# Out-projection in half-width parts, a new opening of the MLP, an activation table loaded ahead, a reordered projection and a bias sum on TensorE, in a one-core adaLN block

## The chip, the cores and the metric

The kernel runs on one core of a Trainium2 chip. The metric is the device time of one execution in microseconds, lower is better; it is given as the median of several executions. Engines are called TensorE (PE in the profile, PEld for its weight loads), VectorE (DVE), ScalarE (ACT), GpSimd (POOL) and SyncE (SP, which here only issues transfers).

## The reference

`x` has 4 batch rows of 512 tokens with 256 features. All arithmetic is float32. Cut to what matters:

```python
mod = (silu(c) @ wmod).reshape(4, 6, 1, 256)       # sa, ca, ga, sb, cb, gb (ga, gb kept at least 0.25 from zero)
h = layernorm(x) * (1 + ca) + sa
x = x + ga * attention_layer(h)
h = layernorm(x) * (1 + cb) + sb
x = x + gb * expert_layer(h)

def attention_layer(x):                             # 32 heads of 8, blocks of 128 tokens, causal in a block
    q, k, v = split(rmsnorm(x, w1) @ w_qkv.T)       # q and k with rotary positions
    x = x + softmax(mask(q @ k.T / sqrt(8))) @ v @ w_o.T
    gate, value = split(rmsnorm(x, w2) @ w_up.T)    # 512 each
    return x + (silu(gate) * value) @ w_down.T

def expert_layer(x):                                # 704 hidden features, 8 experts of rank 16, top 2
    g, u = x @ Wg.T, x @ Wu.T
    out = silu(g) * u @ Wd.T
    for each expert e, with weight w_e (zero unless among the two best of softmax(x @ Wr.T)):
        hid = silu(g + 2 * x @ Ag[e].T @ Bg[e].T) * (u + 2 * x @ Au[e].T @ Bu[e].T)
        out = out + w_e * 2 * hid @ Ad[e].T @ Bd[e].T
    return out
```

## The kernel before

**Layout.** Features lie on the partitions, tokens along the free dimension: a batch row is two tiles (KT = 2) of 128 partitions by 512 tokens. PSUM is one tensor `bank` of eight banks, each 128 by 512 float32. Matmuls that feed a decision or a large sum are split: an operand is kept as a high part and a low part in a reduced format (`n_hi`, `n_lo`, `w_hi`, `w_lo`), and three matmuls (`w_lo` by `n_hi`, `w_hi` by `n_hi`, `w_hi` by `n_lo`) take the place of one (`normed`, L1425 to L1429; `project_v`, L1496 to L1498). Other matmuls are plain float32; the trace shows each as two pieces.

**Order.** Each engine has its own instruction list, written out by hand, with semaphore waits between them; a `Signal` counts per batch row. The four batch rows are written one after another (`row_steps` of each engine). Work for the next row is placed inside the current row: `ahead = 1` marks it. For a batch row TensorE's order is:

1. Attention in 8 units of 128 tokens and 16 heads. A unit has scores for the maximum (`scores_for_max`, L1533 the mask, L1561 the product), transposes of the maxima (`max_transposed`, L1569), shifted scores (`shifted_scores`, L1533 and L1595), which need GpSimd's spread queries (`spread_queries`, L578 and three of L581), and contexts (`contexts`, L1623), which need ScalarE's exponentials (L798 to L803). VectorE takes the maxima (`unit_max`, L1142) and divides (`normalise`, L1163 and L1165). The maxima for the units run two units ahead. In units 2 to 7 the next row's first norm (`front`) is worked in; at u == 7 TensorE takes the mean of its squares (`mean_squares`, L1456, 64 matmuls of one column).
2. The out-projection (L1656 to L1662): for kt = 0 and 1 it waits for the four units of that half of the heads, and makes both feature tiles over 512 tokens. VectorE adds the residual (L1193, `x1_ready`), ScalarE makes `n_hi` (L829) and the squares (L685), VectorE `n_lo` (L1198).
3. The MLP up-projection, four tiles m with a gate and a value part each (L1670 to L1685). In tile 0's gate part (`mlp_high`, `mlp_low`) TensorE waits for high and low parts of each feature tile in turn. Behind tile 0 come the 64 matmuls for the second mean square, behind tile 3 the spread of the next row's deviation (`spread_rstd`, L1465, eight small matmuls). Then the down-projection (L1695).
4. `front_projections`: the next row's query, key and value projections, interleaved with the second norm of this row (`rest`): mean, then `project_qk` 0 and 1, `swap` 0 (L1475, the rotary partner), the mean of squares, `project_qk` 2, the spread of the deviation, `project_v(0)`, `swap` 1, `project_v(1)`, `project_qk` 3, `swap` 2. VectorE's order beside it is `front_rope`: centre, sine product 0 (L1095), inverse (L1045), rotary sum 0 (L1101), scaling of the second norm (`scale`, L1051), low part 0 (L1106), sine product 1, sum 1, low part 1, the second norm's low parts (L1065). ScalarE's order beside it: copy 0, squares, copy 1 (L715), deviation (L691), high part 0 (`rope_high`, L719), copy 2, values 0 (L723), high part 1, values 1, and then, once the fourth projection is through, the second norm's high parts (L735). SyncE moves the high and low parts into the stacked score operands (`stack_tile`, L409, 12 transfers a tile), as soon as high part 0 is there.
5. The expert layer, 6 tiles in three variants (base, best expert, second). At its end VectorE multiplies the two experts' rank-16 products with their weights (L1366, k = 0 and 1) into `silu_out[0]` and `silu_out[1]`, adds the two (L1369), and TensorE multiplies the sum with `bd` (L1867), two matmuls which complete the output in banks 6 and 7. In between stand the first score matmuls of the next row. VectorE scales and adds (L1375), SyncE stores.

**Tables.** ScalarE's functions need a table; a change of table is an instruction of its own (`ACT_TABLE_LOAD`). `preload_act_table` places it by hand. For the exponential of a new row nothing is placed, so it stands ahead of L803.

**Modulation columns.** `mod_all` holds the six modulation vectors of all rows; `mod` (L1149) and `front_mod` (L1077) are copies of the current and the next row's columns, made by VectorE.

**Memory.** `tile_f` and `arena_r` are the same memory; the rotary results in `tile_f` 4 and 5 lie where the spread queries of unit 1 go.

## Time and profile before

| | us |
|---|---|
| median of three runs (675.08 to 676.12) | 676.1 |
| the profiled execution | 675.88 |
| its span | 674.0 |
| TensorE busy | 627.5 (93%) |
| VectorE busy | 408.1 (61%) |
| ScalarE busy | 316.1 (47%) |
| GpSimd busy | 196.5 (29%) |
| mean granted TensorE clock | 0.968 |

The span runs from the first to the last instruction; the rest of the execution's time lies around it. A busy time is a sum over the whole span, so it says which engine has no room, and not what a single stage waits for. For that one reads the timeline: start, duration, engine and line of each group of instructions, and in brackets how long the engine had been idle and who released it. TensorE's matmuls overlap, so the distance from start to start is the cost of one.

### The profile page before, as it was taken

To read this page: it belongs to the slowest core of one execution; us is meant where nothing else is said; L and a number is where in the kernel's file an instruction comes from. 1 tells how busy PE (TensorE), PEld (TensorE's weight loads), DVE (VectorE), ACT (ScalarE), POOL (GpSimd) and SP (SyncE) were. 2 spreads that over 40 slices of the span, in tenths; PEclk is the share of its full clock that TensorE was granted. 3 is DMA by queue.
4 is the path that set the end of the run, shared out by engine and by line. 5 is a ranking of instruction groups with operands and counts; after the bars stand their busy time and mean duration, and the time that the engine had idled before them with its cause. 6 is when DMAs were issued, how large, how long until landed. Compare 5 with 4: busy or idle time off the path is not lost.

```text
span 674.0 us, 13925 instructions
## 1 busy us (share of the span) xinstructions
PE 627.5 (93%) x5784; PEld 419.7 (62%) x5784; DVE 408.1 (61%) x623; ACT 316.1 (47%) x478; POOL 196.5 (29%) x264
## 2 busy tenths in 40 slices
PE   5779999999999999999999998999999999969996
PEld 3645566577864666667774565766785565637772
DVE  2895644677467653668557564468647654447554
ACT  3736463356444355257444345437543544417441
POOL 1156640024016670033015662023103773000000
PEclk8689999999999999999999999999999999978997
DMA  8644000034022000025012100004102100000000
GB/s 329 227 121 132 3 3 1 1 79 110 1 62 94 2 2 2 1 51 138 1 32 64 63 3 2 1 14 123 53 1 63 64 2 2 1 0 1 1 2 31
DMA packets 16456, 31.77 MB, mean 47 GB/s; under 512 B 5060, under 2 KB 5828, under 8 KB 16260
## 3 DMA queue, kind: packets, MB, share of 16 engines
q1 hardware_dynamic: 14856, 27.98, 13.8%
q0 software_dynamic: 1152, 2.36, 1.3%
q8 instruction: 46, 0.75, 0.5%
q10 hardware_dynamic: 384, 0.52, 0.3%
q14 instruction: 18, 0.15, 0.1%
HBM read 12.99 MB, written 2.10 MB: 22 GB/s over the span
## 4 chain that ended last, share of the span: by engine, by line
PE 69%; DVE 13%; ACT 7%; SPq 4%; issue 4%; DMA 1%; POOL 0%; DVEq 0%; ACTq 0%; POOLq 0%
PE bank L1623 8%; PE bank L1533 7%; PE bank L1429 5%; PE bank L1425 5%; PE bank L1426 5%; SPq L409 4%; PE bank L1695 4%; PE bank L1561 3%; PE bank L1595 3%; PE bank L1790 3%; PE bank L1569 3%; PE bank L1792 3%; PE bank L1791 2%; PE bank L1659 2%; PE bank L1816 2%
## 5 line engine op out<-in xcount | busy, mean ns | idle before, releaser
L1142 DVE TENSOR_REDUCE neg_max<-bank 128x8 f32<-128x1024 f32 x64 | 77.6, 1223 | 45.7 <-PE bank L1561 45.2
L1332 DVE TENSOR_TENSOR arena<-arena,bank 128x512 f32<-128x512 f32 (+1 forms) x72 | 49.5, 688 | 72.5 <-ACT arena L864 70.7
L1425 PE MATMUL bank<-n_hi,w_lo 128*128 128x512 f32 x200 | 86.5, 433 | 6.4 <-ACT n_hi L829 3.0
L1533 PE MATMUL bank<-mask 128*128 128x512 bf16 x256 | 78.5, 389 | 5.0 <-ACT n_hi L679 2.2
L1429 PE MATMUL bank<-n_lo,w_hi 128*128 128x512 f32 x200 | 81.4, 407 | 0.7
L864 ACT ACTIVATE arena<-bank 128x512 f32<-128x512 f32 (+1 forms) x72 | 43.0, 597 | 82.7 <-PE bank L1792 47.7
L1426 PE MATMUL bank<-n_hi,w_hi 128*128 128x512 f32 x200 | 80.3, 402 | 0.0
L803 ACT ACTIVATE tile_f<-bank 128x1024 f32<-128x1024 f32 x56 | 57.2, 1025 | 32.6 <-PE bank L1595 32.0
L581 POOL TENSOR_SCALAR arena_r<-q_st,const 100x512 fp32r<-100x512 f32 x96 | 65.2, 693 | 0.0
L560 POOL TENSOR_TENSOR k_wide<-n_lo,head_of 128x512 fp32r<-128x512 f32 x30 | 32.4, 1084 | 104.9 <-DMA n_lo<-k_st 104.9
L534 POOL TENSOR_TENSOR tile_f<-tile_f,const 128x512 f32<-128x512 f32 x16 | 22.2, 1392 | 138.6 <-ACT tile_f L715 138.6
L774 ACT CAST q_st<-bank 4x512 fp32r<-4x512 f32 x32 | 18.5, 578 | 75.9 <-PE bank L1569 75.9
L1623 PE MATMUL bank<-tile_f,v_ex 128*32 128x128 f32 x1024 | 52.5, 276 | 1.5 <-ACT tile_f L803 1.5
L1317 DVE TENSOR_TENSOR arena_r<-arena,arena_r 128x512 fp32r<-128x512 f32 (+1 forms) x72 | 51.3, 714 | 4.1 <-ACT arena_r L879 3.2
L1595 PE MATMUL bank<-arena_r,k_st 100*128 100x512 f32 x128 | 53.1, 496 | 0.0
L1163 DVE RECIPROCAL arena<-bank 128x128 f32<-128x128 f32 x32 | 30.6, 957 | 36.6 <-PE bank L1623 36.6
L1425 PEld LDWEIGHTS bank<-n_hi,w_lo 128*128 128x128 f32 x200 | 38.4, 192 | 22.3 <-ACT n_hi L829 6.3
L1623 PE MATMUL bank<-tile_f,ones_ex 128*32 128x128 f32 x1024 | 51.6, 273 | 0.0
L879 ACT CAST arena_r<-arena 128x512 fp32r<-128x512 f32 (+1 forms) x72 | 44.0, 613 | 11.0 <-DVE arena L1332 3.7
L578 POOL TENSOR_TENSOR arena_r<-q_st,const 100x512 fp32r<-100x512 f32 x32 | 34.7, 1084 | 46.8 <-ACT q_st L774 43.3
L1429 PEld LDWEIGHTS bank<-n_lo,w_hi 128*128 128x128 f32 x200 | 38.2, 191 | 14.2 <-DVE n_lo L1198 3.3
L1426 PEld LDWEIGHTS bank<-n_hi,w_hi 128*128 128x128 f32 x200 | 38.6, 193 | 9.1 <-issue 1.7
(177 smaller groups left out, 1182.2 us busy)
## 6 DMA issues: line engine op xcount, KB each, us to landing
q_st<-arena_r SPq DMA_DIRECT2D x96, 64.0 KB, 2.1
k_st<-arena_r SPq DMA_DIRECT2D x52, 64.0 KB, 2.0
k_st<-arena_r POOLq DMA_DIRECT2D x36, 64.0 KB, 2.3
h_next<-in_x SPq DMA_DIRECT2D x4, 512.0 KB, 3.7
tile_f<-in_x SPq DMA_DIRECT2D x4, 512.0 KB, 4.9
out<-arena SPq DMA_DIRECT2D x4, 512.0 KB, 2.6
n_lo<-k_st SPq DMA_DIRECT2D x24, 64.0 KB, 2.0
n_hi<-q_st SPq DMA_DIRECT2D x24, 64.0 KB, 2.0
```

The lines of the kernel that those rows point to most:

```text
L581: last = nc.gpsimd.tensor_scalar(q_ex[u % 2][0:KS, :, hh, :], src, con("head")[0:KS, hh:hh + 1], 1.0, ALU.mult, ALU.mult)
L803: nc.scalar.activation(prob[a], scores, ACT.Exp, scale=SCALE).then_inc(exp_done.sem, 1)
L879: nc.scalar.copy(ff_hl[j % 4][0][0:width], pair_tmp[j % 2][0:width]).then_inc(ff_hi.sem, 1)
L1142: nc.vector.tensor_reduce(neg_max[:, 2 * a:2 * a + 2, MROW:KS], slot(("s1", n)).rearrange("p a (h s) -> p a h s", s=P), AX_X, ALU.max, neg ...
L1317: nc.vector.tensor_tensor(to, pair_tmp[j % 2][0:width], ff_hl[j % 4][0][0:width].bitcast(F32), ALU.subtract)\
L1332: nc.vector.tensor_tensor(pair_tmp[n % 2][0:width], silu_out[n % 2][0:width], up, ALU.mult)\
L1425: nc.tensor.matmul(to, wl[:, at], n_hi[:, kt, :], start=kt == 0, stop=False)
L1426: nc.tensor.matmul(to, wh[:, at], n_hi[:, kt, :], start=False, stop=False)
L1429: last = nc.tensor.matmul(to, wh[:, at], n_lo[:, kt, :], start=False, stop=kt == KT - 1)
L1533: nc.tensor.matmul(to, mask[:, 0, :], mask[:, which:which + 1, :].broadcast_to([P, GH, P]), start=True, stop=False)
L1595: last = nc.tensor.matmul(to[:, g, :], k_st[0:KS, half * GQ + gq, blk * P:(blk + 1) * P], q_ex[u % 2][0:KS, gq], start=False, stop=True)
L1623: last = nc.tensor.matmul(tile, weights, prob[a][:, at:at + P], start=a == j == kind == 0, stop=a == j == 1, skip_group_check=True)
```

## The change

Seven edits go together.

- **Out-projection in parts.** Each matmul covers 256 tokens. The order is first half of the heads for both token halves, then the second half of the heads for token half 0 (which needs units 4 and 5 only), then for token half 1 (all units). Token half 1 goes to banks 2 and 5. VectorE adds four pieces of half width; `x1_ready` counts those of token half 1.
- **Mean square of the next row** (`mean_squares(front, row, 1, 1)`) moves behind the out-projection. `variance(1, row)` moves behind VectorE's low parts, and ScalarE waits for it before it overwrites the squares.
- **MLP opening.** For tile 0, all matmuls with high parts of gate and value come first, then all with low parts.
- **Table ahead.** The table of the exponential is loaded after the last product of a row, ahead of the casts of the maxima.
- **Third projection ahead.** `project_qk(2)` goes ahead of the second norm's mean square, and `project_v(0)` ahead of the spread.
- **Bias on TensorE.** VectorE's sum is gone; TensorE accumulates both products with `bd`, four matmuls in place of two.
- **Smaller ones.** GpSimd's first quarter of the spread queries becomes a `tensor_scalar` like the other three; the copies `mod` and `front_mod` are gone; at the start of row 0 VectorE takes the maximum of unit 1 before the low part of tile 3, and GpSimd waits for that low part before it begins unit 1.

```diff
@@ GpSimd
-                nc.gpsimd.tensor_tensor(q_ex[u % 2][0:KS, :, 0, :], src,
-                                        con("head")[0:KS, 0:1].unsqueeze(2).broadcast_to([KS, GQ, P]), ALU.mult)
-                for hh in range(1, GH):
+                for hh in range(GH):
                     last = nc.gpsimd.tensor_scalar(q_ex[u % 2][0:KS, :, hh, :], src,
...
+            pool.wait_ge(rope_lo.sem, 4)
             unit_begun(0, 1, 0)
@@ ScalarE
+                if not last:
+                    act.wait_ge(front.square_mean.sem, front.square_mean.count(row, 2, 1))
                 squares(rest, 0, h)
...
                 if not last:
+                    nc.scalar.preload_act_table(ACT.Exp)
                     for u in range(AHEAD):
                         max_to_rows(row, u, 1)
@@ VectorE
-                if not is_last:
-                    variance(1, row)
 
                 dve.wait_ge(h_moved.sem, h_moved.count(row, 1))
-                for t in range(KT):
-                    dve.wait_ge(o_proj.sem, o_proj.count(row, t + 1))
-                    nc.vector.tensor_tensor(h[:, t, :], h[:, t, :], bank[:, t, :], ALU.add).then_inc(x1_ready.sem, 1)
+                for half in range(2):
+                    tokens = slice(half * S // 2, (half + 1) * S // 2)
+                    for t in range(KT):
+                        dve.wait_ge(o_proj.sem, o_proj.count(row, half * KT + t + 1))
+                        last = nc.vector.tensor_tensor(h[:, t, tokens], h[:, t, tokens], out_bank(half, t), ALU.add)
+                        if half:
+                            last.then_inc(x1_ready.sem, 1)
...
+                if not is_last:
+                    variance(1, row)
                 inverse(rest, row, 0, 0)
...
-                dve.wait_ge(z_steps.sem, z_steps.count(row, 2))
-                nc.vector.tensor_tensor(silu_out[0], silu_out[0], silu_out[1], ALU.add).then_inc(z_steps.sem, 1)
                 if not is_last:
                     unit_max(row, 1, 1)
...
             second_keys()
+            unit_max(0, 1, 0)
             rope_low(0, 3, 0)
-            unit_max(0, 1, 0)
@@ TensorE
                 swap(row, 0, 1)
+                project_qk(row, 2, 1)
                 mean_squares(rest, row, 1, 0)
-                project_qk(row, 2, 1)
+                project_v(0)
                 spread_rstd(rest, row, 1, 0)
-                project_v(0)
                 swap(row, 1, 1)
...
-                        elif u == 7:
-                            mean_squares(front, row, 1, 1)
...
-                for kt in range(KT):
-                    pe.wait_ge(ctx_done.sem, ctx_done.count(row, (kt + 1) * BLOCKS))
+                for kt, units, half in ((0, BLOCKS, 0), (0, BLOCKS, 1), (1, BLOCKS + BLOCKS // 2, 0), (1, UNITS, 1)):
+                    pe.wait_ge(ctx_done.sem, ctx_done.count(row, units))
                     for t in range(KT):
-                        last = nc.tensor.matmul(bank[:, t, :], plain("o")[:, kt * D + t * P:kt * D + (t + 1) * P],
-                                                ctx_n[:, kt, :], start=kt == 0, stop=kt == KT - 1)
+                        last = nc.tensor.matmul(out_bank(half, t), plain("o")[:, kt * D + t * P:kt * D + (t + 1) * P],
+                                                ctx_n[:, kt, half * S // 2:(half + 1) * S // 2], start=kt == 0,
+                                                stop=kt == KT - 1)
...
+                if not is_last:
+                    mean_squares(front, row, 1, 1)
+
+                def first_up():
...
+                    for kt in range(KT):
+                        pe.wait_ge(rest.n_hi_ready.sem, rest.n_hi_ready.count(row, kt + 1))
+                        for part in range(2):
+                            nc.tensor.matmul(to[part], wl[:, at[kt][part]], n_hi[:, kt, :], start=kt == 0, stop=False,
+                                             skip_group_check=True)
+                            nc.tensor.matmul(to[part], wh[:, at[kt][part]], n_hi[:, kt, :], start=False, stop=False,
+                                             skip_group_check=True)
+                    for kt in range(KT):
+                        pe.wait_ge(rest.n_lo_ready.sem, rest.n_lo_ready.count(row, kt + 1))
+                        for part in range(2):
+                            last = nc.tensor.matmul(to[part], wh[:, at[kt][part]], n_lo[:, kt, :], start=False,
+                                                    stop=kt == KT - 1, skip_group_check=True)
+                    return last
...
-                pe.wait_ge(z_steps.sem, z_steps.count(row, 3))
-                for t in range(KT):
-                    last = nc.tensor.matmul(bank[:, 6 + t, :], plain("bd")[:, t * P:(t + 1) * P], silu_out[0],
-                                            start=False, stop=True, skip_group_check=True)
+                for k in range(2):
+                    pe.wait_ge(z_steps.sem, z_steps.count(row, k + 1))
+                    for t in range(KT):
+                        last = nc.tensor.matmul(bank[:, 6 + t, :], plain("bd")[:, t * P:(t + 1) * P], silu_out[k],
+                                                start=False, stop=k == 1, skip_group_check=True)
                 last.then_inc(y_ready.sem, 1)
```

## Rows read from the trace of the kernel before

**Rows 1.** The page: busy times by engine; the contexts among the costliest groups.
```profile
PE 627.5 (93%) x5784; PEld 419.7 (62%) x5784; DVE 408.1 (61%) x623; ACT 316.1 (47%) x478; POOL 196.5 (29%) x264
...
L1623 PE MATMUL bank<-tile_f,v_ex 128*32 128x128 f32 x1024 | 52.5, 276 | 1.5 <-ACT tile_f L803 1.5
```

**Rows 2.** Timeline, end of attention of batch row 1 (start, us, engine, line, [idle before]).
```profile
257.90 0.74 PE L1456 MATMUL bank<-const,arena 128*32 128x1 f32 x64
...
258.87 3.67 PE L1659 MATMUL bank<-arena,w_plain 128*128 128x512 f32 x8 [0.23 <-issue]
259.14 0.29 DVE L1165 TENSOR_TENSOR arena<-bank,arena 128x128 f32<-128x128 f32 x1
...
261.79 1.48 DVE L1193 TENSOR_TENSOR h<-h,bank 128x512 f32<-128x512 f32 x2 [2.29 <-PE bank L1659]
...
263.29 0.50 PE L1425 MATMUL bank<-n_hi,w_lo 128*128 128x512 f32 x1 [0.74 <-ACT n_hi L829]
...
266.77 0.71 PE L1456 MATMUL bank<-const,arena 128*32 128x1 f32 x64
```

**Rows 3.** Timeline, change-over from batch row 0 to batch row 1.
```profile
204.88 0.58 ACT L774 CAST q_st<-bank 4x512 fp32r<-4x512 f32 x1 [3.84 <-PE bank L1569]
...
206.60 1.98 PE L1867 MATMUL bank<-arena,w_plain 128*128 128x512 f32 x4
...
208.42 0.60 PE L1569 MATMUL bank<-const,neg_max 128*100 128x128 f32 x4
...
209.02 0.60 PE L1533 MATMUL bank<-mask 128*128 128x512 bf16 x2
...
209.66 1.28 ACT L803 ACT_TABLE_LOAD   x1
...
210.95 2.17 ACT L803 ACTIVATE tile_f<-bank 128x1024 f32<-128x1024 f32 x2
...
212.99 0.43 PE L1623 MATMUL bank<-tile_f,v_ex 128*32 128x128 f32 x8
```

**Rows 4.** Timeline, projections and second norm in batch row 1.
```profile
289.81 1.02 PE L1475 MATMUL bank<-tile_f,const 128*128 128x512 f32 x2
...
291.21 0.71 PE L1456 MATMUL bank<-const,arena 128*32 128x1 f32 x64 [0.37 <-ACT arena L685]
291.70 1.29 POOL L534 TENSOR_TENSOR tile_f<-tile_f,const 128x512 f32<-128x512 f32 x1 [1.99 <-ACT tile_f L715]
...
292.38 1.17 DVE L1101 TENSOR_TENSOR tile_f<-tile_f 128x512 f32<-128x512 f32 x1
...
293.36 1.05 PE L1465 MATMUL bank<-const,rest_rstd 128*128 128x128 f32 x8
...
294.45 1.41 DVE L1051 SCALAR_TENSOR_TENSOR arena<-arena,mod,bank 128x512 f32<-128x512 f32 x2 [0.91 <-PE bank L1465]
...
296.72 0.69 DVE L1095 TENSOR_TENSOR tile_f<-bank,const 128x512 f32<-128x512 f32 x1
...
299.52 1.33 ACT L735 ACTIVATE n_hi<-arena,mod 128x512 fp32r<-128x512 f32 x2 [0.18 <-PE bank L1429]
...
300.30 0.19 PEld L1425 LDWEIGHTS bank<-n_hi,w_lo 128*128 128x128 f32 x1 [0.78 <-ACT n_hi L735]
```

**Rows 5.** Timeline, first units of batch row 0.
```profile
43.92 1.59 POOL L578 TENSOR_TENSOR arena_r<-q_st,const 100x512 fp32r<-100x512 f32 x1 [3.47 <-DMA q_st<-arena_r]
...
45.49 2.45 POOL L581 TENSOR_SCALAR arena_r<-q_st,const 100x512 fp32r<-100x512 f32 x3
...
48.30 1.01 PE L1533 MATMUL bank<-mask 128*128 128x512 bf16 x2 [1.60 <-POOL arena_r L581]
```

**Rows 6.** The tail: timeline, and windows (busy by engine, then granted clock, DMA share, GB/s).
```profile
663.54 1.45 DVE L1366 TENSOR_TENSOR arena<-arena,bank 128x512 f32<-128x512 f32 x2
...
665.77 3.78 PE L1867 MATMUL bank<-arena,w_plain 128*128 128x512 f32 x4 [1.51 <-DVE arena L1369]
...
664.00:666.00 2.00, 0.49 (x2) 0.23 (x2) 1.61 (x3) 0.00 (x0) 0.00 (x0) 0.65 0.00 0
```

67 lines of the change are left out of this document (30 added, 37 removed).

## The prediction, made before the changed kernel was run

> **What bounds the kernel now.** I read the page's busy times first: TensorE is busy for 93% of the span, far ahead of VectorE, ScalarE and GpSimd [rows 1]. So a change is worth what it does to TensorE's own work and to the few stretches in which TensorE waits. I then read the timeline of the four places that the diff touches, and in each the distance from one TensorE start to the next, since its printed ends overlap. Times below are from batch row 1 (its end of attention and its projections), from the change-over from batch row 0 to 1, from the start of batch row 0 and from the tail; the pattern repeats three times for a change-over or a projection stage, four times for an end of attention. The sum is made against the profiled execution: 675.88 us, of which 674.0 are its span. That is 0.2 below the median of 676.1.
>
> **End of attention, with the MLP's opening.** Now: 64 tiny matmuls for the next row's mean square (0.74 us and a gap of 0.23), then the out-projection, eight pieces 0.43 us apart (3.44 us), each of its four matmuls being two pieces. VectorE adds the first half 0.34 us after that half's last piece has gone out, ScalarE makes its high part, and the first MLP matmul starts 0.98 us after the last piece has gone [rows 2]. From there the first MLP tile takes 3.48 us to the next row of tiny matmuls, where 12 matmuls at 0.233 us and a gap of 0.1 would be 2.9; the rest is the wait for the low parts.
> After: the out-projection starts about 0.77 us earlier. It is 16 pieces of half width; I take 3.55 us, between 3.44 (no cost for more weight loads) and 3.73 (0.233 each, as matmuls of this many passes take). Four half-width adds: a 128-column operation took 0.29 and a 512-column one 0.69 to 0.74 [rows 2], so 0.42 by the line between them. They follow one another, and the first feature tile is complete at start + 3.86 where it was complete at start + 3.61. With 0.77 gained ahead and 0.25 lost, the MLP opens 0.52 earlier. The moved tiny matmuls (0.64 to 0.74 and a gap) fit into the 1.1 us in which TensorE waits for the adds and the high part; were that cover gone, they'd cost 0.7 again. All high parts go first, eight matmuls or 1.9 us, and in these VectorE gets both low parts done (each about as long as a 512-column add), so 0.59 of waiting goes too: -1.1 a batch row. In the last row no tiny matmuls stand in the way, so only +0.25 - 0.6 = -0.35. ScalarE's new wait, with the squares and the deviation queued behind it, ends 0.8 us before ScalarE comes to it; the variance, later on VectorE, is wanted only behind the last MLP tile. Sum: 3 x -1.1 - 0.35 = **-3.65**; from -0.7 to -1.4 a row, -2.3 to -4.6.
>
> **Change-over to the next row.** The two bias terms are added by VectorE now (0.69), and TensorE then runs two matmuls in four pieces, 0.43 apart, from 206.60, right behind the score matmuls, with no wait. 1.82 us later, after a wait of 0.1 for the maximum, come the transposes (0.43), then a wait of 0.16 for GpSimd's spread queries, then the first shifted scores at 209.02, and 3.97 us on the contexts, nearly all of it TensorE's own work [rows 3]. After: eight pieces, since fp32 accumulation costs TensorE as much as any matmul: +1.72. VectorE's maximum comes some 0.35 earlier and GpSimd's spread is shorter (its first quarter becomes an operation like the other three), but both were waited for only 0.1 and 0.16, and TensorE now arrives 1.5 us later than either. The first shifted scores come at 210.5, +1.5. The table load of 1.28 us stands between the cast of the maxima and the first exponential. Ahead of the casts it lies in a stretch of 3.8 us without ScalarE work, and costs nothing. On TensorE it removes some 0.1 of waiting; +1.4 remains by the contexts. Nothing later takes that back: before the contexts TensorE idles 1.5 us in 1024 instructions [rows 1]. The output's store is later by 1.6 us and still lands before the first normalise. The copies of the modulation columns end before the scores that VectorE waits for, so removing them is nothing. Sum: 3 x 1.4 = **+4.2**; 1.1 to 1.7 each.
> The Trainium skill, "ScalarE: Activation LUTs", section "What ACT_TABLE_LOAD costs", adds a drain of 1.38 us to a load of 1.28. The row shows the exponential starting 10 ns behind the load [rows 3], so here there's no drain; by the page the load ahead would be worth 1.4 us more to ScalarE.
>
> **Third projection ahead of the squares.** Now TensorE is through with the swap at 290.67 (289.81 + 0.86) and stands until the squares let the tiny matmuls go at 291.21: 0.54 idle. After, the third projection (1.40) fills that, and the tiny matmuls start at 292.17, 0.96 later. Behind them come the first value projection (1.49) and only then the spread of the deviation: 294.30 for 293.36. VectorE's scaling follows 1.09 later: 295.4 for 294.45. VectorE works in a written order: scaling (1.41), low part (0.7), then the second swap's product with the sine, which starts at 297.4 where it started at 296.72; then the sum, ScalarE's high part (0.62), the copy of the values (0.58), and behind these ScalarE's high parts of the second norm, at 300.06 for 299.52. TensorE, whose fourth projection now ends 0.4 earlier, waits for exactly that: its first expert matmul stood 0.78 behind it and stands at 300.84 for 300.30 [rows 4]. So the 0.54 that's filled is given back as 0.54 more delay. The router chain that follows runs on VectorE and ScalarE and shifts whole. The stack transfers on SP's queue start 0.5 later, no later than the matmuls beside them. Sum: 3 x 0.55 = **+1.65**, from -0.5 (the delay absorbed) to +0.95 (the whole delay passed on).
> One detail of that step: the first rotary sum took 1.17 us beside a GpSimd multiplication which ended at 292.99, while its neighbours of the same size take 0.69 [rows 4]. Begun at 293.4 it is free of it, so its high part, on which SP's queue waits, is 0.5 and not 0.96 late. The Trainium skill, "SBUF — State Buffer", says in its section on the shared port pair that a VectorE operation with two SBUF inputs and a GpSimd one exclude each other; the row agrees.
>
> **Start of batch row 0.** GpSimd's spread of the first queries is three pieces of 0.82 behind one of 1.59, and TensorE stands 1.60 for it [rows 5]. Four equal pieces end some 0.8 us earlier or more, and the maximum goes ahead of a low part. The new wait on GpSimd has only the second unit's queries and keys behind it, which need the maxima anyway. TensorE runs at half clock there, which eats part of the gain: **-0.8**, from 0 to -2.0 (the clock may rise sooner).
>
> **Tail.** Now the last product comes at 663.54 and 664.3, the sum ends at 665.7, TensorE needs 3.78 us for four pieces, and the output scaling starts at 669.60. The granted clock was 1.00 until 664 and 0.65 in 664 to 666: it fell to 1.2 GHz at about 664.6, before the wait that the edit removes [rows 6]. After, TensorE starts at 664.3, eight pieces on end. At 2.4 GHz they end at 667.75, -1.6. At 1.2 GHz throughout they take 6.7 and end at 671.0, +1.4. If the clock falls as now and rises under the unbroken work, about 0. I take **-0.7**, between a clock that holds and one that falls and recovers. The Trainium skill, "TensorE: Matmul & The Clock Gate", Part 1, says that activity releases the throttle, on a grid that doesn't restart with the kernel. By that rule the same code can fall on either side; the trace has only this one tail.
>
> **Sum:** -3.65 + 4.2 + 1.65 - 0.8 - 0.7 = +0.7. 675.88 + 0.7 + 0.2 to the median = **676.8 us**.
>
> **Rivals.** (a) Forecast, near no change: the gain at the end of attention pays for the longer change-over. (b) Faster: VectorE's order absorbs the later second norm, so that the third projection fills 0.5 us three times (-1.5 where I have +1.65), with the other terms as they are: 676.1 - 2.45 = 673.7. For it: TensorE's idle before the squares is plain in the rows; against it: between the scaling's end (295.86) and the sine (296.72) VectorE has a low part of about 0.7 to do, so a later scaling pushes the sine at once [rows 4]. (c) Slower: the added matmuls of the tail at half clock. The point is 664.6: if the clock falls before the eight pieces and stays, +1.4 in place of -0.7, 678.9. For it: the four pieces of now ran their whole length at 0.50; against it: they stood behind a wait of 1.5 us, which is gone. (d) The edit's parallelism doesn't show at all, because the moved tiny matmuls delay the MLP's opening: -0.5 for -1.1, 678.6; this adds to the slower side.
>
> **How the numbers follow.** (a) 0.42, (b) 0.23, (c) 0.20, (d) 0.15. About 0.2% (1.35 us) is what a measurement of this kernel can tell from no change. Around 676.8 the unknown costs (0.3 a time in the thrice repeated terms, the clock at two places) leave some 1.5 us either way, so part of (a) lies above 677.45 and a little below 674.75, and part of (b), (c) and (d) within. Faster 0.25, same 0.40, slower 0.35. The range 673.3 to 679.1 holds (b) at its near edge and (c) and (d), and leaves out cases in which two of them add up. The likeliest case alone is 675.3 to 678.3.
>
> **What would show it.** Profile after: eight pieces of the bias matmul at each change-over, no table load behind ScalarE's casts, contexts 1.4 us further from the last score matmul of before; the first expert matmul waiting over 1 us for ScalarE; the tiny matmuls of the next row between out-projection and MLP with no wait for the low parts; the granted clock in the last 8 us. Wrong would be: TensorE waiting at the change-over already now, the second norm's chain starting on time, or longer attention units.

## The result, and the profile of the changed kernel

| us | before | changed |
|---|---|---|
| median of 15 runs each | 675.2 (673.3 to 676.1) | 672.2 (669.4 to 674.2) |
| the profiled execution | 675.88 | 673.77 |
| its span | 674.0 | 672.0 |
| TensorE busy | 627.5 | 630.7 |
| mean granted TensorE clock | 0.968 | 0.985 |

The ratio is 0.9953, with an interval from 0.9939 to 0.9967: 3.2 us faster, between 2.2 and 4.1. That is below the predicted range of 673.3 to 679.1. Percentages of the experiments are turned into us with 674.5, about the median of before in each of them.

To see where the time went, I cut both profiles at the same TensorE, ScalarE and VectorE starts. A batch row begins with its first contexts (L1623 of before). "Attention" goes from there to the first out-projection matmul, "MLP" to the first down-projection matmul, "projections" to ScalarE's first high part of the second norm, "experts" to VectorE's first product with the expert weights (L1366), "change-over" to the next row's first contexts. In the last row the tail goes from that product to the output scaling.

| us, rows 0 / 1 / 2 / 3 | before | changed | predicted difference | found |
|---|---|---|---|---|
| start to first contexts | 54.92 | 53.58 | -0.8 | -1.34 |
| attention | 46.97 / 45.88 / 46.71 / 41.28 | 46.13 / 45.03 / 45.02 / 41.29 | | -3.37 |
| MLP | 19.47 / 19.47 / 19.48 / 19.51 | 19.11 / 19.12 / 19.14 / 19.12 | -3.65 with the line above | -1.44 |
| projections | 21.17 / 21.18 / 21.19 / 16.98 | 21.52 / 21.51 / 21.52 / 16.98 | +1.65 | +1.01 |
| experts | 61.52 / 61.25 / 61.17 / 58.56 | 60.98 / 60.95 / 61.21 / 58.31 | 0 | -1.05 |
| change-over | 8.94 / 8.94 / 8.95 | 10.25 / 10.25 / 10.28 | +4.2 | +3.95 |
| tail | 6.06 | 6.18 | -0.7 | +0.12 |

The sum is -2.1, the difference of the spans, where the timings say -3.2. Of the further 1.1 some 0.5 is the start, which varies from one execution to the next: to the first contexts it took 51.6 to 53.6 us (mean 52.8) in the eight profiles of kernels with the changed start, and 54.1 to 55.4 (mean 54.6) in the seven with the old one (e6 and e14 apart). By these means the start is worth 1.8 and not the 1.3 of the profiled pair. Where the other 0.6 lies is not shown.

The -1.05 of the expert stage also holds a piece that belongs to one profile. In row 0 the kernel before has 61.52, and the seven other profiles of kernels with its copies of the modulation columns have 61.12 to 61.27.

**End of attention, batch row 1, changed kernel** (timeline: start, duration, engine, line, [idle before]); compare [rows 2].

```profile
256.61 3.72 PE L1654 MATMUL bank<-arena,w_plain 128*128 128x256 f32 x16
...
259.14 1.65 DVE L1190 TENSOR_TENSOR h<-h,bank 128x256 f32<-128x256 f32 x4 [1.11 <-PE bank L1654]
260.26 0.71 PE L1453 MATMUL bank<-const,arena 128*32 128x1 f32 x64
...
261.17 0.50 PE L1671 MATMUL bank<-n_hi,w_lo 128*128 128x512 f32 x1 [0.20 <-ACT n_hi L833]
...
263.14 1.10 PE L1678 MATMUL bank<-n_lo,w_hi 128*128 128x512 f32 x4
264.16 0.71 PE L1453 MATMUL bank<-const,arena 128*32 128x1 f32 x64
```

The 64 small matmuls at 260.26 lie in the wait for the adds; only 0.20 of waiting is left ahead of the MLP. It opens 4.56 behind the out-projection's start, where it was 4.42 in [rows 2]. The low parts follow the high ones with no wait, and the first tile takes 2.99 where it took 3.48.

**Change-over from row 0 to row 1, changed kernel** (timeline); compare [rows 3].

```profile
203.86 3.70 PE L1881 MATMUL bank<-arena,w_plain 128*128 128x512 f32 x8
...
207.40 0.60 PE L1566 MATMUL bank<-const,neg_max 128*100 128x128 f32 x4
...
207.84 0.59 PE L1530 MATMUL bank<-mask 128*128 128x512 bf16 x2
...
208.92 1.02 ACT L807 ACTIVATE tile_f<-bank 128x1024 f32<-128x1024 f32 x1 [0.31 <-PE bank L1592]
...
211.58 0.42 PE L1620 MATMUL bank<-tile_f,v_ex 128*32 128x128 f32 x8
```

From the bias matmuls to the transposes it is 3.54 now and was 1.82: +1.72, as four more pieces at 0.43. The wait for the spread queries (0.16) is gone, and from the first mask matmul to the contexts it is 3.74 now and was 3.97, since no table load stands ahead of the exponential.

**Projections, batch row 1, changed kernel** (timeline); compare [rows 4].

```profile
289.56 0.71 PE L1453 MATMUL bank<-const,arena 128*32 128x1 f32 x64
...
290.73 0.68 DVE L1102 TENSOR_TENSOR tile_f<-tile_f 128x512 f32<-128x512 f32 x1
...
292.81 1.41 DVE L1058 SCALAR_TENSOR_TENSOR arena<-arena,mod_all,bank 128x512 f32<-128x512 f32 x2 [1.40 <-PE bank L1462]
...
294.73 0.68 DVE L1096 TENSOR_TENSOR tile_f<-bank,const 128x512 f32<-128x512 f32 x1
...
297.25 1.33 ACT L739 ACTIVATE n_hi<-arena,mod_all 128x512 fp32r<-128x512 f32 x2
...
298.02 0.49 PE L1422 MATMUL bank<-n_hi,w_lo 128*128 128x512 f32 x1 [0.73 <-ACT n_hi L739]
```

Measured from the down-projection (275.73 here, 278.35 before), the scaling is 0.98 later, the second sine product 0.63, the high part 0.35 and the first expert matmul 0.34. The high part stood behind 0.18 of waiting for TensorE's fourth projection in [rows 4]; here no wait is printed with it.

**The tail of the changed kernel** (timeline; under it three windows: busy by engine, granted clock, DMA share, GB/s); compare [rows 6].

```profile
661.31 1.45 DVE L1366 TENSOR_TENSOR arena<-arena,bank 128x512 f32<-128x512 f32 x2
...
662.05 5.40 PE L1881 MATMUL bank<-arena,w_plain 128*128 128x512 f32 x8
667.49 1.41 DVE L1373 SCALAR_TENSOR_TENSOR arena<-bank,mod_all,h 128x512 f32<-128x512 f32 x2 [4.72 <-PE bank L1881]
```

```profile
662.00:664.00 2.00, 1.99 (x4) 0.91 (x4) 0.69 (x2) 0.00 (x0) 0.00 (x0) 0.52 0.00 0
664.00:666.00 2.00, 2.00 (x5) 0.79 (x3) 0.00 (x0) 0.00 (x0) 0.00 (x0) 0.62 0.00 0
666.00:668.00 2.00, 1.45 (x4) 0.38 (x2) 0.51 (x1) 0.00 (x0) 0.00 (x0) 1.00 0.00 0
```

TensorE starts at 662.05 without a wait, but the clock is at its lower level (1.2 GHz) from there until about 665.5. The eight pieces take 5.40, and nothing is left of the gain.

### The profile page after: what moved, and what is told of

Same layout as the page of the kernel before. It is cut to its first block, busy times and chain, and to the rows that moved or that the text cites. A ratio compares the mean times of both kernels' runs of the same rounds, so it can differ in the third digit from the quotient of the medians.

```text
span 672.0 us, 14011 instructions
## 1 busy us (share of the span) xinstructions
PE 630.7 (94%) x5832; PEld 429.7 (64%) x5832; DVE 400.1 (60%) x619; ACT 315.0 (47%) x478; POOL 184.3 (27%) x264
## 4 chain that ended last, share of the span: by engine, by line
PE 71%; DVE 15%; ACT 9%; issue 4%; DMA 0%; POOL 0%; DVEq 0%; SPq 0%; ACTq 0%; POOLq 0%
PE bank L1620 8%; PE bank L1530 7%; PE bank L1422 5%; PE bank L1426 5%; PE bank L1423 5%; PE bank L1708 4%; PE bank L1558 3%; PE bank L1592 3%; PE bank L1803 3%; PE bank L1566 3%; PE bank L1805 3%; PE bank L1804 3%; PE bank L1881 2%; PE bank L1829 2%; PE bank L1462 2%
## 5 line engine op out<-in xcount | busy, mean ns | idle before, releaser
L584 POOL TENSOR_SCALAR arena_r<-q_st,const 100x512 fp32r<-100x512 f32 x128 | 86.8, 696 | 54.7 <-ACT q_st L778 54.6
L1422 PE MATMUL bank<-n_hi,w_lo 128*128 128x512 f32 x184 | 80.5, 437 | 5.4 <-ACT n_hi L739 3.8
L1426 PE MATMUL bank<-n_lo,w_hi 128*128 128x512 f32 x184 | 74.1, 403 | 0.2
L1423 PE MATMUL bank<-n_hi,w_hi 128*128 128x512 f32 x184 | 73.8, 401 | 0.0
L1592 PE MATMUL bank<-arena_r,k_st 100*128 100x512 f32 x128 | 52.8, 494 | 0.0
L1620 PE MATMUL bank<-tile_f,ones_ex 128*32 128x128 f32 x1024 | 51.6, 273 | 0.0
L1422 PEld LDWEIGHTS bank<-n_hi,w_lo 128*128 128x128 f32 x184 | 35.3, 192 | 18.6 <-ACT n_hi L739 6.5
L1426 PEld LDWEIGHTS bank<-n_lo,w_hi 128*128 128x128 f32 x184 | 35.1, 191 | 10.3 <-DVE n_lo L1072 1.8
L1423 PEld LDWEIGHTS bank<-n_hi,w_hi 128*128 128x128 f32 x184 | 35.4, 192 | 9.2 <-issue 2.4
L1803 PE MATMUL bank<-arena_r,w_lo 128*128 128x512 f32 (+1 forms) x96 | 38.4, 400 | 2.6 <-DVE arena_r L1309 2.1
```

The source lines that it names most:

```text
L584: last = nc.gpsimd.tensor_scalar(q_ex[u % 2][0:KS, :, hh, :], src, con("head")[0:KS, hh:hh + 1], 1.0, ALU.mult, ALU.mult)
L1422: nc.tensor.matmul(to, wl[:, at], n_hi[:, kt, :], start=kt == 0, stop=False)
L1423: nc.tensor.matmul(to, wh[:, at], n_hi[:, kt, :], start=False, stop=False)
L1426: last = nc.tensor.matmul(to, wh[:, at], n_lo[:, kt, :], start=False, stop=kt == KT - 1)
L1592: last = nc.tensor.matmul(to[:, g, :], k_st[0:KS, half * GQ + gq, blk * P:(blk + 1) * P], q_ex[u % 2][0:KS, gq], start=False, stop=True)
L1620: last = nc.tensor.matmul(tile, weights, prob[a][:, at:at + P], start=a == j == kind == 0, stop=a == j == 1, skip_group_check=True)
```

## The experiments

Each kernel was timed against the kernel before. The time differences have an uncertainty of about 1 us either way, so the stages of the profiles decide between readings that lie closer than that.

**The bias sum alone on TensorE (e1).** Kernel before, with this one edit:

```diff
-                nc.vector.tensor_tensor(silu_out[0], silu_out[0], silu_out[1], ALU.add).then_inc(z_steps.sem, 1)
...
-                pe.wait_ge(z_steps.sem, z_steps.count(row, 3))
+                for k in range(2):
+                    pe.wait_ge(z_steps.sem, z_steps.count(row, k + 1))
```

> The kernel before, with only the bias sum moved to TensorE (four matmuls with bd, VectorE's add gone). Theory: TensorE has no idle time at the change-over, so each of the three change-overs costs the 1.72 us of four more pieces less some 0.3 of waiting: +1.4 to +1.5 each, +4.3 in all, and the tail between -1.6 and +1.4: 678 to 680 where before is 675.2. In the profile the first contexts of a row stand 1.4 us further from the last score matmul. Rival, the sum is free because VectorE's add was waited for: at most +0.5 us, with the first shifted scores starting no later.

Ratio 1.0068 (1.0048 to 1.0087): +4.6 us. The change-over is 10.66, 10.66 and 10.65 us for 8.94: +1.71 a row, eight pieces in full. So the theory holds, and VectorE's add was not waited for. Its timeline also shows the table load where it stands when nothing is placed by hand:

```profile
209.57 0.59 PE L1531 MATMUL bank<-mask 128*128 128x512 bf16 x2
209.77 0.58 ACT L774 CAST q_st<-bank 4x512 fp32r<-4x512 f32 x1 [5.32 <-PE bank L1567]
...
210.37 1.28 ACT L803 ACT_TABLE_LOAD   x1
...
212.74 0.60 PE L1531 MATMUL bank<-mask 128*128 128x512 bf16 x2 [0.23 <-ACT tile_f L803]
```

The exponentials come behind the load, and TensorE waits 0.23 for the first of them ahead of its fourth group of mask matmuls. From the first mask matmul (209.57) to the contexts (213.71) that makes 4.14, where the changed kernel has 3.74.

**VectorE's sum put back into the changed kernel (e2).**

> The changed kernel with VectorE's add of the two bias terms restored and two matmuls with bd. Theory: the change-overs fall by 1.3 us each, so 3.9 below the changed kernel, 668.3, that is -7 us against before (ratio 0.990). Rival (the sum on TensorE costs nothing in the changed kernel): 672, ratio 0.995.

Ratio 0.9887 (0.9869 to 0.9906): -7.6 us. The change-over is 8.56, 8.57 and 8.56, which is 1.7 less than with the change and 0.38 less than before. So one edit costs 4 to 5 us, and the rest of the change is worth nearly 8.

**End of attention and MLP opening alone (e3), and the small matmuls' move alone (e5).** e3 is the kernel before with the out-projection in parts, the four half-width adds, `first_up` and the moved mean square; e5 has only the last, with the variance and ScalarE's wait that go with it:

```diff
-                        elif u == 7:
-                            mean_squares(front, row, 1, 1)
...
+                if not is_last:
+                    mean_squares(front, row, 1, 1)
```

> The kernel before, with only the out-projection in parts, the moved mean square and the MLP opening. Theory: -1.2 us in batch rows 0 to 2 and -0.4 in the last, -4.0 in all: 671.2, ratio 0.994. Rival, the gain is given back before the row's end (by the transfers of the next row's stacks or by VectorE): above -2 us, with the first score matmul of the next row less than 0.7 us earlier.

> The kernel before, with only the next row's mean square moved behind the out-projection (and the variance and ScalarE's wait with it). The prediction's step: 0.77 us a row ahead of the out-projection, hidden behind the adds and the first high part, -2.3 in all. What the traces of before and of the first two runs suggest: the stage from the first contexts to the out-projection 0.8 shorter in batch rows 0 and 1 and 1.7 in row 2, where these 64 small matmuls stood still for 0.7 us with no semaphore to wait for: -3.2 us, ratio 0.995, and no such stall left. Rival (a stall of that kind comes with the small matmuls wherever they stand): it is there again behind the out-projection, -2.3 or less.

e3: ratio 0.9918 (0.9903 to 0.9934), -5.5 us; e5: 0.9942 (0.9925 to 0.9959), -3.9 us. Attention takes 46.14, 45.01 and 45.02 us in both. The MLP stage is unchanged in e5 (19.48 to 19.50) and 0.35 shorter in all four rows of e3. So the move of the squares is worth 0.83 and 0.87 in rows 0 and 1 and 1.69 in row 2, where the stall is gone, and parts and opening together 0.35 a row; in e3 that is 4.8 in sum, for the 4.0 expected. Against the rival of e3, nothing of the gain is given back later in the row.

**The out-projection whole again (e10, e15).** e10 is e8 (below) and e15 is e9 (below), each with eight pieces of 512 columns and two adds, but with the new opening.

> e8_vecsum_oldproj (changed kernel, VectorE's sum, old projection order) with the out-projection whole again: eight pieces of 512 columns and two adds, but squares behind it and all high parts of the MLP's first tile ahead of the low ones. The prediction priced the parts by themselves at +0.25 a batch row and the opening at -0.6 (together -0.35; measured -0.36). Theory A, both prices are right: out-projection to first down-projection matmul 18.9 us instead of 19.14, in sum -1.0 against e8, thus -9.3 against before. Theory B, the parts carry the gain and the order of the opening little: 19.4 or more, so -7.2 or worse.

> e9_best_tail (old projection order, VectorE's sum in rows 0 to 2, TensorE's two products in the last row) with the out-projection whole again, as in e10_whole_oproj. e10 showed 19.03 us from out-projection to first down-projection matmul where the parts have 19.13, so -0.4 against e9, -8.6 against before in one lot. Rival: the two measured ratios of e8 and e10 (0.9877 and 0.9885) mean that whole is slower somewhere else: then -7.7.

e10: 0.9885 (0.9869 to 0.9901), -7.8 us; e15: 0.9856 (0.9835 to 0.9877), -9.7 us. The MLP stage takes 19.00 to 19.03 in both, where the parts had 19.12 to 19.14. So the parts by themselves cost 0.1 a row, and the opening brings 0.45. Theory A of e10 had the sign, with 0.25 for what is 0.1. Against its own partner e10 is 0.5 slower and e15 1.5 faster; only the stages tell that the whole form is ahead by some 0.4. The -8.6 expected of e15 lies inside its interval (-8.3 to -11.1) and the rival's -7.7 outside.

**The projection order alone (e4), undone (e11), and half of it (e12).**

```diff
+                project_qk(row, 2, 1)
                 mean_squares(rest, row, 1, 0)
-                project_qk(row, 2, 1)
+                project_v(0)
                 spread_rstd(rest, row, 1, 0)
-                project_v(0)
```

> The kernel before, with only the new order in the projections (third projection ahead of the mean square, first value projection ahead of the spread). The prediction's step: the first expert matmul 0.54 us later a row, +1.65 in all, 676.8. What the changed kernel's trace suggests: 0.33 later at the first expert matmul and most of it absorbed by the row's end, so +0.3, between 0 and +1: 675.5. Rival (the filled 0.54 us is a gain): -1.5, 673.7.

> The changed kernel with the old projection order alone put back. The prediction's step (third projection ahead costs 0.55 us in each of three rows) gives -3.2 - 1.65 = -4.9 us against before. Theory now: the second norm's high parts start 0.33 earlier a row (21.18 instead of 21.52 from the first down-projection matmul), but the expert stage behind is 0 to 0.3 longer for it, so between -3.2 and -4.1.

> The changed kernel with VectorE's sum, the third projection ahead of the squares' mean as in the change, but the spread of the deviation still ahead of the first value projection. Theory A, what counts is when the second norm's scaling can start: the spread is no longer behind 1.49 us of value projection, waits for ScalarE and VectorE some 0.7 us, the scaling starts 0.4 to 0.7 earlier than in the changed order and the high parts stand at 21.2 or less; against before -7.6 to -9. Theory B, TensorE's own order is the bound: the wait ahead of the spread delays the fourth projection and with it the expert layer by 0.7 a row, 21.9, so -6 or worse.

e4: 1.0001 (0.9985 to 1.0018), 0 us. e11: 0.9932 (0.9917 to 0.9947), -4.6, which is 1.4 better than the changed kernel. The timing lies nearer to the prediction's -4.9 than to the -3.2 to -4.1 expected; its interval (-3.6 to -5.6) holds the one and a part of the other. The pair e2 and e8 says 0.7 for the same edit. The mean of the three is 0.7, and all agree on the stage: 21.50 to 21.52 with the new order, 21.16 to 21.20 with the old. e12 keeps the third projection ahead but has the spread ahead of the value projection: 21.40, 0.9881 (0.9865 to 0.9898), -8.0 us. By the stage that is between its two theories (the timing alone would fit the first): of the 0.34 of the new order, 0.23 is the third projection ahead of the squares and 0.11 the value projection ahead of the spread.

**The start of row 0 alone (e6), and the table alone (e7).** e6 has GpSimd's four equal pieces and the maximum ahead of the low part; e7 has one line:

```diff
+                    nc.scalar.preload_act_table(ACT.Exp)
                     for u in range(AHEAD):
                         max_to_rows(row, u, 1)
```

> The kernel before, with only GpSimd's first quarter as the other three and VectorE's maximum of unit 1 ahead of the low part of tile 3 in batch row 0. Theory: the first contexts of row 0 come 1.3 us earlier (53.6 for 54.9) as in the changed kernel, nothing elsewhere: -1.3, more in executions in which the clock is high there. Rival, the edit is only in the noise of that stage, whose start varies by itself: 0 to -0.5.

> The kernel before, with only the table of the exponential loaded ahead. Theory: the change-over from the bias terms to the first contexts takes 8.56 us in the run with VectorE's sum and 8.95 before; the table is the part that stood between the casts and the first exponential, so 0.1 to 0.4 us a row, -0.3 to -1.2 in all, because TensorE's own work bounds the stage. Rival, the whole load was on the path: -1.28 a row, -3.8 in all.

e6: 0.9971 (0.9958 to 0.9983), -2.0 us. Its first contexts come at 51.83, 3.1 earlier than before, but attention in row 0 takes 48.10 for 46.97, with a wait of 1.0 for VectorE's maximum that the profile of before does not have. So "nothing elsewhere" does not hold, and part of the earlier start is the clock: from 44 to 56 us it is at 1.00 in e6, and it is 0.85, 0.50 and 0.80 in the three stretches of 4 us in before. In the changed kernel GpSimd's spread takes 3.12 us for what took 4.02 from the first to the last of [rows 5]:

```profile
43.16 3.12 POOL L584 TENSOR_SCALAR arena_r<-q_st,const 100x512 fp32r<-100x512 f32 x4 [3.02 <-ACT q_st L778]
```

e7: 0.9993 (0.9982 to 1.0004), -0.5, not to be told from nothing; its change-over is 8.84, 8.83 and 8.83, so 0.11 a row. e6 alone leaves the change-over at 8.94. Both are in e2 and e8, which have 8.56, and the timelines say why that is more than the two apart. Counted from VectorE's first product, e6 starts the first mask matmul of the shifted scores at 4.80 for 4.97, since GpSimd is done earlier, and then TensorE waits 0.23 for the exponential that stands behind the table load. e7 has that exponential at 6.09 for 6.90, but the mask at 4.98 as before. e8 has the mask at 4.81 and the wait is gone. Neither edit pays in full until the other is there; no run has these two alone.

**VectorE's sum and the old projection order (e8), and the tail apart (e9).** e8 is e2 with the old projection order. e9 is e8 with TensorE's two products in the last row. Where TensorE takes the bias terms it differs from the changed kernel by this (VectorE's sum is back in rows 0 to 2):

```diff
-                for k in range(2):
-                    pe.wait_ge(z_steps.sem, z_steps.count(row, k + 1))
+                for k in range(2 if is_last else 1):
+                    pe.wait_ge(z_steps.sem, z_steps.count(row, k + 1 if is_last else 3))
```

> The changed kernel with VectorE's sum of the bias terms and with the projections in the order of before. Theory from the run with the projections alone: the new order costs 0.33 us at the first expert matmul, and 0 to 0.3 of it is left at the row's end, so this is between 0 and 1 us faster than the run with VectorE's sum: 666.3 to 667.3. Rival (the new order gains in the changed kernel, where the out-projection no longer precedes it in the same way): 1 us slower, 668.3.

> The changed kernel with the old projection order, with VectorE's sum back in batch rows 0 to 2, and TensorE's two products with bd only in the last row. So it differs from e8_vecsum_oldproj (-8.3 us against before) in the tail alone. Theory A, the tail is priced by where the granted clock falls: eight pieces at 2.4 GHz cost 3.74 us behind the first product (0.74), 4.48 in all; the tail of e8, which ran wholly at 2.4 GHz, took 4.25, and that of before 6.06. Then -8.1 if the clock holds in both, and down to -6.9 if the eight pieces meet the low clock (5.44 + 0.74 as in the changed kernel). Theory B, the removed wait of 1.5 us is what let the clock fall: the tail is 4.48 in every execution, where e8's is a mixture of 4.25 and 6.05, so -9 or better.

e8: 0.9877 (0.9863 to 0.9892), -8.3 us; e9: 0.9878 (0.9862 to 0.9894), -8.2 us. Tail of e8, and the clock of one stretch of it:

```profile
655.00 1.44 DVE L1366 TENSOR_TENSOR arena<-arena,bank 128x512 f32<-128x512 f32 x2
...
657.22 1.99 PE L1882 MATMUL bank<-arena,w_plain 128*128 128x512 f32 x4 [1.51 <-DVE arena L1369]
...
659.24 1.41 DVE L1375 SCALAR_TENSOR_TENSOR arena<-bank,mod_all,h 128x512 f32<-128x512 f32 x2 [2.08 <-PE bank L1882]
```

```profile
658.00:660.00 2.00, 1.21 (x3) 0.19 (x1) 0.76 (x2) 0.00 (x0) 0.00 (x0) 1.00 0.00 0
```

The same code as before's, with the same wait of 1.51, takes 4.25 at 2.4 GHz and took 6.06 in [rows 6]. TensorE's eight pieces in e9:

```profile
654.61 3.70 PE L1884 MATMUL bank<-arena,w_plain 128*128 128x512 f32 x8
658.35 1.41 DVE L1376 SCALAR_TENSOR_TENSOR arena<-bank,mod_all,h 128x512 f32<-128x512 f32 x2 [3.03 <-PE bank L1884]
```

4.48 in all. Over the profiles, the VectorE form had 4.25 or 4.26 where the clock held (e8, e10, e12, e13) and 6.04 to 6.23 where it had fallen (before, e2, e4 to e7, e14), with 5.67 in e3; the TensorE form had 4.48 (e1, e9, e11) and 6.18 (changed, e15). e15's tail has the same code as e9's and took 6.18. So theory B of e9 falls: the wait does not make the clock fall, and taking it away does not hold it. Where the fall of the clock lands decides 1.7 to 1.8 us, the edit 0.2.

**The copies of the modulation columns alone (e13).** Kernel before, with `columns(row, c)` in place of `mod` and `front_mod`, and without the two copies of a row and their semaphores (two pieces of the edit):

```diff
-                nc.vector.tensor_copy(mod[:], mod_all[:, :, bass.ds(row, 1)].rearrange("p c b -> p (c b)"))\
-                    .then_inc(mod_row.sem, 1)
...
-                            front_modulation(row, 1)
```

> The kernel before, with the copies of the modulation columns removed alone (both copies of each row, and their two semaphores; the columns are read where they lie). The prediction priced this at nothing. Theory A, the copies or their semaphores cost the expert stage: from the second norm's high parts to the first bias product the four rows take 241.1 to 241.6 us together in all six kernels without them and 242.1 to 242.5 in all with them, so -0.8 us, spread over the stage. Theory B, the 0.8 comes from the other edits together: the stage stays at 242.2, and the time within 0.3 of before.

0.9978 (0.9964 to 0.9992): -1.5 us, between 0.5 and 2.4. The expert stage takes 61.45, 60.76, 60.96 and 58.19: 241.36 for 242.50. So theory A holds. Over all profiles the four rows take 242.1 to 242.5 in the eight kernels with the copies (mean 242.2) and 241.1 to 241.6 in the nine without (mean 241.3): 0.9 between the means, and no overlap. There is more: the stall of row 2 that e14 is about is gone too (attention 45.86 for 46.71). The gain in the expert stage is not at one place: in row 1, from 8.24 to 54.62 us behind the second norm's high part TensorE runs the same instructions that run from 8.14 to 54.13 in e13, and from about 23 us on the difference grows in small steps, some 2 ns a matmul. The durations of VectorE's and ScalarE's operations there are the same in both. What makes the matmuls follow one another faster isn't settled; the edit may also move the buffers behind the two copies to other addresses, which no run separates.

**TensorE's instruction stream shifted (e14).** In row 2 of before the timeline shows an idle time that no semaphore ends:

```profile
414.61 0.65 PE L1456 MATMUL bank<-const,arena 128*32 128x1 f32 x53
415.95 0.29 PE L1456 MATMUL bank<-const,arena 128*32 128x1 f32 x11 [0.69 <-issue]
```

```diff
+                for _ in range(pad):
+                    nc.tensor.matmul(bank[0:32, norm.where, 0:1], sq[:, 0, 0:32], con("mean")[:, 0:1],
+                                     start=True, stop=False, skip_group_check=True)
...
-            mean_squares(front, 0, 0, 0)
+            mean_squares(front, 0, 0, 0, pad=24)
```

> The kernel before with 24 more one-column matmuls ahead of the first mean square of batch row 0 (the first of them repeated, each overwritten by the next), so that TensorE's instruction stream is 24 matmuls longer from there on. Their own cost is some 0.3 us. Theory A, the stall of 0.7 us inside the 64 small matmuls of batch row 2 (415.95 us) hangs on where the instruction stream stands when TensorE comes to matmuls shorter than their delivery: it goes, shrinks or turns up in another batch row. Theory B, it belongs to that place or that moment: 0.7 us at 416.2 again.

1.0053 (1.0034 to 1.0071): +3.6 us. The 64 small matmuls of row 2 have no gap now, but a new one stands in the second mean square of row 0, the group after the padded one:

```profile
12.04 2.04 PE L1454 MATMUL bank<-const,arena 128*32 128x1 f32 x47 [1.89 <-ACT arena L685]
13.88 0.23 PE L1459 MATMUL bank<-const,arena 128*32 128x1 f32 x3
...
21.18 0.70 PE L1459 MATMUL bank<-const,arena 128*32 128x1 f32 x34 [1.57 <-ACT arena L685]
24.08 0.60 PE L1459 MATMUL bank<-const,arena 128*32 128x1 f32 x30 [2.20 <-issue]
...
418.69 0.74 PE L1459 MATMUL bank<-const,arena 128*32 128x1 f32 x64
```

The first contexts come 4.5 us later (59.37 for 54.92). Of that 2.2 lies between the start of the padded group and the spread behind it: the 24 added matmuls, 48 pieces, took 1.84 us, six times the 0.3 expected. Why they are so slow isn't shown. Another 2.1 is the new stall.

I counted TensorE's recorded instructions from the start: matmuls, weight loads and the 205 semaphore waits and drains between them. The gaps of this kind within a run of small matmuls stand at these numbers: 450 in every kernel but e14 (0.85 to 2.12 us, in the modulation's matmuls), 706 in e14 (2.20), 8130 in before, e1, e4, e6 and e7 (0.42 to 0.85), and 5314 in e1 (0.42). All are 450 plus a multiple of 256: 706 is 450 + 256, 5314 is 450 + 19 x 256, 8130 is 450 + 30 x 256. e1 executes 16 instructions more by then and stalls at the same number, and so at another of the 64 matmuls. The gap is therefore tied to the instruction count, in blocks of 256.

Not every such edge stalls, and the trace shows which do. Its instruction queue q8 moves 46 packets of 16,384 bytes in each of the 17 profiles, about one for 256 of TensorE's instructions. The lines are the whole of before, the window 413.2 to 414.6 of before, and the window 409.5 to 410.6 of e13 (DMA view):

```profile
q8 instruction: 46, 0.75, 0.5%
...
q8 instruction: 1, 0.02, 5.9%
...
q8 instruction: 1, 0.02, 5.4%
```

I take the packets in order, the first with number 450. In before the packet that goes with number 8130 ends at 414.57, and TensorE goes on at 415.95, 1.38 later. In e13 it ends at 410.51, and number 8130 runs at 414.19 without a gap, at the same matmul. Over the 765 edges of all profiles no instruction starts less than 1.2 us behind the end of its packet, and each gap above has 1.2 to 1.6 between the two. Where number 8130 has no gap, 3.7 us or more lie between. In before, e1, e4, e6 and e7 the packet was 3.1 to 3.5 us behind the edge before it, where the median over before's packets is 0.25; in e13 it was 0.32. With the squares behind the out-projection (e3, e5) it is as late, but TensorE comes to number 8130 only 4.1 us behind it. So the stall is a block of instructions that arrives late for a stretch in which TensorE goes through them fast. What makes the packet late isn't shown.

Number 450 costs less than its gap. e14 passes it without one, and then waits 1.57 for ScalarE's squares; from the spread ahead of it to these squares it is 5.59 us there and 5.58 in before.

The Trainium skill, "Runtime: NRT & Kernel Launch", section "Instruction fetch mechanics", says that an engine's instruction memory is refilled in blocks of 256 instructions, and that this is mostly hidden because instructions are issued more slowly than they are fetched. The block size agrees with the numbers and the packets here. The hiding holds at nearly all edges; it fails where a late packet meets 64 small matmuls (as the profile counts pieces) and 64 weight loads that go out in 0.74 us.

## Why the prediction missed

The terms are those of its sum, in the order in which it made them.

- **What bounds the kernel: right.** TensorE's own work and the stretches in which it waits accounted for every stage.
- **End of attention: right in the mechanism, three quarters in size.** Predicted -1.1 a row and -0.35 in the last; found -1.20, -1.20 and -0.38 in rows 0, 1 and 3. The earlier start was 0.84 (0.77 predicted), the parts cost 0.1 by e10 (0.25), the opening brought 0.45 (0.59). Row 2 gained 2.03. The step that failed is "the pattern repeats": I read row 1 alone, and row 2's timeline held the stall of 0.69 at an instruction block's edge, 0.85 from start to start. With the squares behind the out-projection it doesn't occur. That made -4.81 of -3.65.
- **Change-over: right.** +1.31 to +1.33 a row for +1.4, of +1.71 for the bias edit alone.
- **Copies of the modulation columns: wrong.** They were set at nothing because they end before anyone waits for them. Their removal alone is worth 0.5 to 2.4 us (e13). Of that the stall of row 2 is one part, which the moved squares take away as well; the part of its own is -0.9 in the expert stage by the means of all profiles (-1.05 in the profiled pair), where no row read ahead of the prediction would have put it. That this term fails is shown; through what mechanism stays open.
- **Third projection: right in sign, mis-sized.** Predicted +0.55 a row, found +0.34. The delays that led there came as worked out (scaling +0.98, sine +0.63). The last step passed the whole of it on to ScalarE's high part, though the row of that operation [rows 4] printed a wait of 0.18 for the fourth projection, and the same paragraph had that projection end earlier. The high part could begin as soon as its inputs were there, so 0.54 less 0.18 is 0.36, which is what came. The timed effect was 0, 0.7 and 1.4 in three pairs.
- The detail of that step held: the rotary sum that took 1.17 beside GpSimd's multiplication took 0.68 at 290.73, begun after it.
- **Start of row 0: within its range.** -0.8 for -1.34 in the profiled pair, -1.8 by the means of all profiles, -2.0 (-1.1 to -2.8) for the edit alone. GpSimd's part was 0.9; the rest was not taken apart, and the executions differ in the clock there: from 48 to 52 us it was 0.50 in before, 0.61 in the changed kernel and 1.00 in e2 and e6.
- **Tail: wrong value, right unknown.** -0.7 predicted, +0.12 found between the two profiles, and +0.23 where both forms run at 2.4 GHz (e9's 4.48 against e8's 4.25). By its own ends (667.75 for 669.60) the -1.6 for a clock that holds should have been -1.85; e9's 4.48 against before's 6.06 makes -1.58, which the -1.6 meets by luck. Either figure compared eight pieces at full clock with four at half; the fair comparison is at the same clock, where four pieces more (1.72) replace the sum and the wait for it (1.51). By the Trainium skill, "TensorE: Matmul & The Clock Gate", Part 1, activity releases the throttle, on a grid that is not the kernel's. The runs agree in so far as the clock did not follow the code: equal code had a tail of 4.48 in e9 and 6.18 in e15.

In sum +0.7 was predicted for the profile's span and -2.1 found. Of the 2.8 between them, 1.2 is the end of attention, 1.05 the expert stage, 0.65 the projections, 0.55 the start and 0.25 the change-over, less 0.8 in the tail. The timings give -3.2, so 1.1 more was missed that the profiled pair doesn't show; some 0.5 of it is the start. Another 0.9 of the distance from 676.8 to 672.2 is none of these steps: the prediction stood on 676.1, the median of three runs, and fifteen gave 675.2.

Rival (b) had the best price, 673.7, but for a reason that didn't hold: VectorE's order did not absorb the delay. Rivals (c) and (d) fell: the clock recovered in the middle of the tail, and the small matmuls found room ahead of the MLP. The range was too narrow because its bounds came from one row of one execution, so neither a stall that occurs once in four rows nor a cost of an edit "at nothing" had a place in it.

The single edits, summed as timed (e1 +4.6, e3 -5.5, e4 0, e6 -2.0, e7 -0.5, e13 -1.5), make -4.9, where the whole change makes -3.2. The stall of row 2 is counted in e3 and in e13, which takes 0.85 off. The table and GpSimd's pieces bring 0.8 more together than apart, which goes the other way. The 1.7 that remain are not located; six timings of 1 us each way leave an uncertainty of some 2.4 us in such a sum. The best kernel run is e15: the change with VectorE's sum kept in rows 0 to 2, the old projection order and the whole out-projection, at 664.8 us, 9.7 below before.

## What to carry to other kernels

Moving an addition from an idle engine onto the one that bounds the kernel costs its full price (1.71 us a row here), unless the removed wait was longer than the added work at the same clock; compare such alternatives at one clock level only. When a pattern repeats, read every repetition: the one row that differs shows a cost of another kind. When a delay is passed along a chain, stop at each operation and subtract the wait that its own row prints.

## What the runs showed of the hardware

- A run of very short matmuls (128 instructions in 0.74 us) can outrun TensorE's instruction supply at a 256th instruction, when the packet with the next block comes late; TensorE went on 1.2 to 1.6 us behind the packet's end. The gaps were 0.42 to 0.85 us in row 2's squares and 0.85 to 2.20 in the first 25 us. The profile prints them as idle time ended by "issue", in the middle of a group that is otherwise one line, and the instruction queue's packets in the DMA view tell whether it is this.
- In the tail, eight pieces on TensorE in place of VectorE's sum and four cost 0.2 us, and the level of the clock there 1.7 to 1.8 us, with the same code on either side of it.
- Reading the modulation columns from where they lie, in place of from a copy, made the four expert stages together 0.9 us shorter by the means of 17 profiles (46.4 us of matmuls in row 1 by 0.4). Why isn't known.
